# Sorted expert units: one transpose for two tiles' rows, and projection weights in a transfer of their own

## The diff under test

The joined weight table in DRAM now holds, for each expert, 64 rows with w1 and w2 side by side (1,024 bytes a row); w3 is read from the input itself. A tile's weights come in two transfers, one of 64 KB to one half of the partitions, one of 32 KB to all 128. Tiles alternate between the halves, and one transpose of a 128x128 block turns the rows of two tiles. The turn of unit g+1 is issued ahead of unit g's projections. A tile's h1 and h2 lie in one bank, so SiLU and the gating product run once for the even and once for the odd tiles, at half the width.

```diff
-        wcat = nc.dram_tensor("wcat", [E, P, WCOL], F32).ap()
+        wcat = nc.dram_tensor("wcat", [E, C, 2 * HID], F32).ap()
...
-                sp.dma_start(wcat[:, 0:C, 0:HID], a["w1"]).then_inc(s_cat, 16)
-                sp.dma_start(wcat[:, C:P, 0:HID], a["w2"]).then_inc(s_cat, 16)
-                sp.dma_start(wcat[:, :, HID:WCOL], a["w3"]).then_inc(s_cat, 16)
+                sp.dma_start(wcat[:, :, 0:HID], a["w1"]).then_inc(s_cat, 16)
+                sp.dma_start(wcat[:, :, HID:2 * HID], a["w2"]).then_inc(s_cat, 16)
...
-                        sp.dma_start(wtile[(TILES * b + i) % NWT], wcat[bass.ds(e, 1)].rearrange("o k n -> (o k) n")
-                                     ).then_inc(s_wt[g], 16)
+                        t = (TILES * b + i) % NWT
+                        sp.dma_start(w12[t // 2][HALF * (t % 2):HALF * (t % 2 + 1)],
+                                     wcat[bass.ds(e, 1)].rearrange("o k n -> (o k) n")).then_inc(s_wt[g], 16)
+                        sp.dma_start(w3t[t], a["w3"][bass.ds(e, 1)].rearrange("o k n -> (o k) n")).then_inc(s_wt[g], 16)
...
-                for i in range(UT):
-                    x = xg[b][piece][:, UT * u - ROWS_AT[piece] + i, :]
-                    for half in range(2):
-                        rows = slice(HALF * half, HALF * (half + 1))
-                        tr = pe.matmul(bank[g % 2][rows, P * i:P * (i + 1)], x, ident[:], start=True, stop=True)
+                at = UT * u - ROWS_AT[piece]
+                for q in range(UT // 2):
+                    tr = pe.transpose(bank[g % 2][:, P * q:P * (q + 1)], xg[b][piece][:, at + 2 * q:at + 2 * q + 2, :]
+                                      .rearrange("p i c -> p (i c)"), ident[:])
...
-                for i in range(UT):
-                    cols = slice(P * i, P * (i + 1))
-                    for half in range(2):
-                        rows = slice(HALF * half, HALF * (half + 1))
-                        mm = pe.matmul(bank[2 + 2 * half + g % 2][:, cols], wtile[(TILES * b + UT * u + i) % NWT][rows, 0:HID],
-                                       xturn[g % 2][rows, cols], start=True, stop=True)
+                for q in range(UT // 2):
+                    w = w12[(TILES * b + UT * u) % NWT // 2 + q]
+                    for part in range(2):
+                        for odd in range(2):
+                            rows = slice(HALF * odd, HALF * (odd + 1))
+                            mm = pe.matmul(bank[2 + 2 * odd + g % 2][:, P * (2 * part + q):P * (2 * part + q + 1)],
+                                           w[rows, HID * part:HID * (part + 1)], xturn[g % 2][rows, P * q:P * (q + 1)],
+                                           start=True, stop=True)
...
             for g in range(NBATCH * UNITS):
-                experts_in(g)
                 if g + 1 < NBATCH * UNITS:
                     turn_slots(g + 1)
+                experts_in(g)
...
-                act.activation(sil[g % 2], bank[2 + g % 2][:], ACT.Silu).then_inc(s_sil, 1)
+                for odd in range(2):
+                    act.activation(sil[g % 2][:, 2 * P * odd:2 * P * (odd + 1)], bank[2 + 2 * odd + g % 2][:, 0:2 * P],
+                                   ACT.Silu).then_inc(s_sil, 1)
...
-                dve.tensor_copy(xturn[g % 2], bank[g % 2][:]).then_inc(s_xT, 1)
+                dve.tensor_copy(xturn[g % 2][:, 0:2 * P], bank[g % 2][:, 0:2 * P]).then_inc(s_xT, 1)
...
-                dve.tensor_tensor(hidden[g % 2], sil[g % 2], bank[4 + g % 2][:], ALU.mult).then_inc(s_hid, 1)
+                for odd in range(2):
+                    cols = slice(2 * P * odd, 2 * P * (odd + 1))
+                    dve.wait_ge(s_sil, 2 * g + odd + 1)
+                    dve.tensor_tensor(hidden[g % 2][:, cols], sil[g % 2][:, cols], bank[2 + 2 * odd + g % 2][:, 2 * P:4 * P],
+                                      ALU.mult).then_inc(s_hid, 1)
```

More of the change, by code:

```diff
@@ L319, in build @@
         gst = gs[1][:].rearrange("p a b -> p (a b)")
[L320 to L323, removed]
+        w12 = [rtf[:, 2 * WCOL * i:2 * WCOL * i + 2 * HID] for i in range(NRT // 2)]
+        w12 += [gst[:, 2 * WCOL * i:2 * WCOL * i + 2 * HID] for i in range(NGT // 2)]
+        w12 += [t[:].rearrange("p k r d -> p (k r d)")[:, 2 * WCOL * i:2 * WCOL * i + 2 * HID]
+                for t in xdt for i in range((NWT - NRT - NGT) // 4)]
+        w3t = [rtf[:, 2 * WCOL * i + 2 * HID + C * j:2 * WCOL * i + 2 * HID + C * (j + 1)]
+               for i in range(NRT // 2) for j in range(2)]
+        w3t += [gst[:, 2 * WCOL * i + 2 * HID + C * j:2 * WCOL * i + 2 * HID + C * (j + 1)]
+                for i in range(NGT // 2) for j in range(2)]
+        w3t += [t[:].rearrange("p k r d -> p (k r d)")[:, 2 * WCOL * i + 2 * HID + C * j:2 * WCOL * i + 2 * HID + C * (j + 1)]
+                for t in xdt for i in range((NWT - NRT - NGT) // 4) for j in range(2)]
         dsil = [[emf[:, DCK * (2 * k + b):DCK * (2 * k + b + 1)] for b in range(2)] for k in range(2)]
@@ L820, in _ @@
             sp.wait_ge(s_pdone, NBLOCK)
-            sp.wait_ge(s_cat, 16 * 5)
+            sp.wait_ge(s_cat, 16 * 4)
             dense_weights()
@@ L1312, in experts_in @@
                 b, u = g // UNITS, g % UNITS
-                pe.wait_ge(s_wt[g], 16 * UT)
+                pe.wait_ge(s_wt[g], 2 * 16 * UT)
                 pe.wait_ge(s_xT, g + 1)
                 if g >= 2:
-                    pe.wait_ge(s_hid, g - 1)
-                for i in range(UT):
-                    cols = slice(P * i, P * (i + 1))
-                    for half in range(2):
-                        rows = slice(HALF * half, HALF * (half + 1))
-                        mm = pe.matmul(bank[2 + 2 * half + g % 2][:, cols], wtile[(TILES * b + UT * u + i) % NWT][rows, 0:HID],
-                                       xturn[g % 2][rows, cols], start=True, stop=True)
+                    pe.wait_ge(s_hid, 2 * (g - 1))
+                for q in range(UT // 2):
[6 more added lines that the diff above has]
+                                           start=True, stop=True)
                 mm.then_inc(s_hh, 1)
@@ L1326, in expert_out @@
                 b, u = g // UNITS, g % UNITS
-                pe.wait_ge(s_hid, g + 1)
+                pe.wait_ge(s_hid, 2 * (g + 1))
                 if g == 0:
@@ L1334, in expert_out @@
                 for i in range(UT):
-                    mm = pe.matmul(bank[6 + g % 2][:, C * i:C * (i + 1)], hidden[g % 2][:, P * i:P * (i + 1)],
-                                   wtile[(TILES * b + UT * u + i) % NWT][:, HID:WCOL], start=True, stop=True)
+                    mm = pe.matmul(bank[6 + g % 2][:, C * i:C * (i + 1)], hidden[g % 2][:, P * (2 * (i % 2) + i // 2):P * (2 * (i % 2) + i // 2 + 1)],
+                                   w3t[(TILES * b + UT * u + i) % NWT], start=True, stop=True)
                 mm.then_inc(s_yy, 1)
@@ L1780, in _ @@
                 if g >= 2:
-                    act.wait_ge(s_hid, g - 1)
-                act.activation(sil[g % 2], bank[2 + g % 2][:], ACT.Silu).then_inc(s_sil, 1)
+                    act.wait_ge(s_hid, 2 * (g - 1))
+                for odd in range(2):
+                    act.activation(sil[g % 2][:, 2 * P * odd:2 * P * (odd + 1)], bank[2 + 2 * odd + g % 2][:, 0:2 * P],
+                                   ACT.Silu).then_inc(s_sil, 1)
                 if g:
@@ L2259, in copy_turned @@
                     dve.wait_ge(s_hh, g - 1)
-                dve.tensor_copy(xturn[g % 2], bank[g % 2][:]).then_inc(s_xT, 1)
+                dve.tensor_copy(xturn[g % 2][:, 0:2 * P], bank[g % 2][:, 0:2 * P]).then_inc(s_xT, 1)
             def gate_hidden(g):
-                dve.wait_ge(s_sil, g + 1)
                 dve.wait_ge(s_hh, g + 1)
```

## What the kernel has to compute

```python
t = _to_tokens(x)                      # 2 x 2048 tokens, 64 features
h = _ln_t(t)
logits = h @ gate_w + gate_b           # 16 experts
top_probs, top_idx = top_k(softmax(logits), 2)
dispatch = sum(one_hot(top_idx) * top_probs / sum(top_probs))
h1 = einsum('bsd,edh->bseh', h, w1)    # w1, w2: 16 x 64 x 128
h2 = einsum('bsd,edh->bseh', h, w2)
out = einsum('bseh,eho->bseo', silu(h1) * h2, w3)   # w3: 16 x 128 x 64
t = t + einsum('bseo,bse->bso', out, dispatch)
```

## Where the time went without the edit

| | |
|---|---|
| timed, median of three | 1093.52 us |
| span of the profiled execution | 1085.8 us |
| PE / DVE / ACT / POOL busy | 955.8 / 850.2 / 780.4 / 350.1 us |
| `rt<-wcat` weight transfers, 96 KB each | 2.1 us to landing (median) |
| 128x128 transposes of float32 (L1090) | 384, 62.1 us busy |
| projections of units (L1321), one half's outputs | 160 matmul instructions, 23.0 us busy |

### Profiler output for the unedited kernel

One profiled execution on the slowest core, in us unless ns is written; L12 is line 12 of the kernel. 1 busy time (PEld: TensorE's weight loads), 2 busy tenths in 40 slices (PEclk: granted clock), 3 DMA queues, 4 the chain that ended last, 5 costly groups with the idle time before them and its releaser, 6 DMA issues.

```text
span 1085.8 us, 47657 instructions
## 1 busy us (share of the span) xinstructions
PE 955.8 (88%) x20374; PEld 563.1 (52%) x20374; DVE 850.2 (78%) x1362; ACT 780.4 (72%) x1520; POOL 350.1 (32%) x391
## 2 busy tenths in 40 slices
PE   4899888899888988898899989998899989799995
PEld 2455545555454544554555545554555545458862
DVE  5689787888977887888889878987698877775464
ACT  3788787887778877878878788887789876433331
POOL 8611131131221401311313223113123123575375
PEclk9899999999999999999999999999999999899997
DMA  3403101100111101011001011011011002256631
GB/s 76 152 16 101 33 16 36 42 17 15 23 35 34 38 3 33 17 36 43 17 15 32 25 34 38 3 35 34 17 42 37 15 15 81 62 144 171 155 76 40
DMA packets 111754, 50.36 MB, mean 46 GB/s; under 512 B 85752, under 2 KB 104504, under 8 KB 111544
## 3 DMA queue, kind: packets, MB, share of 16 engines
q1 hardware_dynamic: 98072, 41.54, 14.8%
q0 software_dynamic: 3072, 3.15, 1.1%
q10 hardware_dynamic: 10400, 2.62, 1.1%
HBM read 24.66 MB, written 10.49 MB: 32 GB/s over the span
## 4 chain that ended last, share of the span: by engine, by line
PE 50%; issue 17%; ACT 14%; DVE 12%; POOL 4%; DMA 1%; SPq 0%; ACTq 0%; DVEq 0%; POOLq 0%
PE ybank L1121 9%; PE ring L1026 8%; PE ring L1101 4%; PE ring L1060 4%; ACT em L1493 3%; PE oss L1136 3%; PE ring L1046 3%; DVE em L1939 3%; PE ring L978 2%; PE ring L1037 2%; PE oss L1139 2%; POOL xs L656 2%; DVE yt L1946 2%; POOL zs L656 2%; ACT gs L1575 2%
## 5 line engine op out<-in xcount | busy, mean ns | idle before, releaser
L1939 DVE TENSOR_TENSOR em<-em,gs 128x1536 f32<-128x1536 f32 (+1 forms) x192 | 300.3, 1583 | 11.5 <-ACT em L1493 10.7
L1493 ACT ACTIVATE em<-ring 128x512 f32<-128x512 f32 x480 | 248.8, 598 | 25.2 <-PE ring L1101 20.9
L1121 PE MATMUL ybank<-em,xdt 64*32 64x64 f32 (+1 forms) x12288 | 180.1, 237 | 26.5 <-issue 25.3
L1121 PEld LDWEIGHTS ybank<-em,xdt 64*32 64x32 f32 x12288 | 150.5, 105 | 88.1 <-issue 60.4
L597 POOL TENSOR_TENSOR ysq<-yg 128x512 f32<-128x512 f32 x72 | 84.5, 1173 | 279.3 <-DVE yg L1959 279.3
L1101 PE MATMUL ring<-rt,lt 128*64 128x512 bf16 x960 | 145.6, 392 | 20.2 <-ACT em L1493 11.7
L1967 DVE TENSOR_TENSOR on<-oss,rr 128x256 f32<-128x256 f32 x96 | 40.4, 421 | 79.3 <-ACT rr L1510 74.4
L604 POOL TENSOR_TENSOR x_t<-on,x_b 128x256 f32<-128x256 f32 x48 | 41.7, 869 | 182.1 <-DVE on L1967 182.1
L1946 DVE SCALAR_TENSOR_TENSOR yt<-xs,col,ybank 128x256 f32<-128x256 f32 x192 | 83.1, 474 | 21.2 <-PE ybank L1121 21.1
L1101 PEld LDWEIGHTS ring<-rt,lt 128*64 128x64 bf16 x960 | 44.4, 109 | 105.3 <-issue 41.3
L604 POOL TENSOR_TENSOR x_b<-on,x_b 128x256 f32<-128x256 f32 x48 | 35.0, 730 | 194.4 <-DVE on L1967 194.4
(11 more groups left out here) (311 smaller groups left out, 1816.2 us busy)
## 6 DMA issues: line engine op xcount, KB each, us to landing
x_b<-x_t SPq DMA_DIRECT2D x48, 128.0 KB
rt<-wcat SPq DMA_DIRECT2D x64, 96.0 KB, 2.1
cm<-bc SPq DMA_DIRECT2D x24, 224.0 KB, 2.6
rt<-lt SPq DMA_DIRECT2D x120, 24.0 KB
sorted_y<-yt ACTq DMA_DIRECT2D x10, 256.0 KB
sorted_x<-h_b SPq DMA_DIRECT2D x4, 512.0 KB, 4.4
cw<-in_L_conv_t_cw SPq DMA_DIRECT2D x6, 320.0 KB
cw<-in_L_conv_b_cw SPq DMA_DIRECT2D x6, 320.0 KB, 3.3
```

The source lines that it names most:

```text
L1121: mm = pe.matmul(ybank[QUAD * q:QUAD * (q + 1), ab, to:to + hi - lo], xdt[m % 2][rows, 8 * (i % 2) + 4 * first + q, r, :], em[rows, p % EM ...
L1493: emptied(act.activation(em[:, p % EM_SLOTS, :, HALF * j:HALF * (j + 1)], o.rearrange("p (h t) -> p h t", h=HEADS), ACT.Exp), "seg", n, i, ...
L1939: dve.tensor_tensor(e, e, gs[n % 2][:, i:i + 1, 0:wide].to_broadcast([P, HEADS, wide]), ALU.mult).then_inc(s_w, 1)
```

## On the chip

Slower: a run takes 4.2% more time than it did.

The changed kernel takes 1137.99 us (median of four runs, 1135.27 to 1146.67) beside 1093.17 us for the kernel before: the ratio is 1.0416, with a 95% interval of 1.0375 to 1.0457. It is slower by some 45 us.

What follows compares the result with a forecast made beforehand. SyncE's issuing was taken to set the end: 37.6 us more issues, slack used up first, put the second batch's gathers 21 us later, so 1093.5 + 21 = about 1115 us, 1101 to 1128 in 8 of 10 cases.

Steps and rivals of the forecast that it cites:

- SyncE's issuing of twice as many weight transfers: On SyncE's queue, 160 weight transfers instead of 80 add 37.6 us of issuing; slower by over 1% had chance 0.84.
- the price of an issue: On SyncE's queue, 0.47 us for each of 80 more weight transfers, from four issues in 1.88 us: 37.6 us more.
- the 9.5 us of waits: SyncE's waits for the scatters, 5.8 + 3.7 us, taken as slack used up first, leaving the last weights about 28 us later.
- batch 1's rows: Row loads behind three of batch 1's units' weights on SyncE, moved to about 1013 us, making batch 0's last product later.
- The last weights: End of SyncE's weight issues: about 28 us later, near 1058 us, landing 2.1 us on, near 1060.5 us.
- the second batch's gathers: GpSimd's gathers at the end: begin near 1069 instead of 1047.67 us and take 29 us, ending 21 us later.
- from the last weights' landing to the store: After the last weights land, projection, SiLU, product, output and copy were to take some 4 us.
- The store: After the last copy, ahead of the second batch's gathers: 4.16 us.
- the shorter turns: On TensorE, two 0.16 us transposes replace 1.02 us of turning, 0.7 us less per unit; alone, batch 0 about 7 us earlier.
- a wait of about 2 us for batch 1's rows: Before the first gathers, taken off TensorE's gain in the case where SyncE's slack covers the second transfers and the kernel takes 1088 us.

## Looking back

### Why the prediction was right on the side and too small

The prediction was 1115 us, in a range of 1101 to 1128; the time is 1137.99 us.

Right: that SyncE's issuing of twice as many weight transfers would set the end. After the change SyncE's queue issues from 939.16 to 1084.6 us with no wait, and TensorE waits 48.4 us for its transfers. With the split of each tile's transfer in two put into the old kernel, and nothing else changed, the kernel is slower by a ratio of 1.0261; with w3 brought by one transfer for four tiles, the changed kernel falls from 1.0416 to 1.0094, at the same bytes. Main cause: 160 issues instead of 80 on one queue that also carries the rows, worth some 27 us by the split in the old kernel, and each issue longer than before (0.446 and 0.479 us instead of 0.333 us), worth some 20 us by the run with the transfers widened to 128 partitions (below), of 45 us in all.

Wrong: the price of an issue. The prediction took 0.47 us for each of the 80 further transfers, the length of a row of four whole 128-partition transfers over four (such a row has three of the gaps between issues; from issue to issue it is 0.52 us), and left the 80 old ones as they were: 37.6 us. But the transfers that replaced them have another form. The one to 64 partitions holds SyncE for 0.479 us, where the old one took 0.333 us, and the w3 transfer behind it for 0.446 us. With the gaps a tile costs 1.29 us (1065.48 to 1066.77 us, from one tile's issue to the next), against about 0.5 us. The issues of the kernel before, as the first 28 in a row and as durations in ns (least, median, most):

```profile
937.30 23.68 SPq L780 DMA_DIRECT2D rt<-wcat  x28
```

```profile
L780 SPq DMA_DIRECT2D rt<-wcat x64: 332/333/1501, 937.3 to 1029.9; - x64
```

The stretch of issues grew from 93.0 us (937.30 to 1030.27) to 145.4 us (939.16 to 1084.6). That is 52.4 us more, and with the 9.5 us of waits that it swallowed, 62 us of work instead of 37.6. With the same two transfers widened to 128 partitions, issues were 0.333 us and the kernel took 1114.71 us, a ratio of 1.0230 to the kernel before that was run beside it: near the forecast, which had priced wide issues, and some 20 us less than the change as it was made. A row that was there beforehand hinted at it: the dense weights' loads to 64 partitions already took 0.444 us (median) to issue in the kernel before, as two of them show:

```profile
L767 SPq DMA_DIRECT2D rstd<-w_by_row x2: 444/444/445, 904.1 to 911.5; - x2
```

Moved with it: batch 1's rows were to be issued near 1013 us and were at 1031.74:

```profile
1031.74 1.79 SPq L795 DMA_DIRECT2D x_t<-sorted_x  x3
```

The last weights were to be issued near 1058 us and were at 1084.14, so the second batch's gathers, forecast near 1069, began at 1097.78.

Too small as well, and partly made up for: from the last weights' landing to the store the prediction allowed some 4 us. The trace has 7.7 us (1086.74 to 1094.47): 2.1 us of projections, 1.90 and 1.91 us of output products of the last two units, 1.4 us of dense work between them and 0.4 us of copy. The granted clock had gone down: in the windows of the changed kernel (time from start; length; busy and instructions of PE, weight loads, DVE, ACT, POOL; clock; DMA share; GB/s) TensorE does nothing in one of them, and its clock is 0.50, the level of 1.2 GHz; around the last units it is 0.52:

```profile
1010.00:1020.00 10.00, 4.15 (x48) 3.55 (x44) 3.06 (x7) 2.46 (x7) 0.00 (x0) 0.85 0.47 112
1020.00:1030.00 10.00, 0.00 (x0) 0.00 (x0) 0.00 (x0) 0.00 (x0) 0.00 (x0) 0.50 0.25 59
...
1080.00:1100.00 20.00, 16.74 (x89) 12.23 (x89) 5.38 (x15) 4.44 (x13) 1.92 (x2) 0.52 0.23 54
```

In the last units the output products of a unit took 1.90 us, where they took 1.03 us before. The store, at 2.57 instead of 4.16 us, gave 1.6 us back. The clock fell where TensorE waited. It lengthened this last part, by an estimated 2.7 us (projections of 2.1 instead of some 1.1 us, products of 1.9 instead of 1.03 us, twice); it did not delay the weights, since SyncE waited for nothing.

Shown in the trace, but not in the time: the shorter turns. The prediction gave them 0.7 us a unit and about 7 us for batch 0, less a wait of about 2 us for batch 1's rows. With SyncE relieved (the changed kernel with a unit's weights in three transfers and no lookup of the experts) the two transposes of a unit took 0.23 to 0.44 us in the chain that ended last, where a unit's turn took 1.02 us before. The stretch from the first expert numbers to the first gather was 6.5 us shorter in the profiled execution, a wait of 2.3 us for batch 1's rows included. But the timed ratio of that kernel, 0.9965 (0.9933 to 0.9997), can't be told from the 0.9999 (0.9970 to 1.0028) of the kernel before with its weights in one transfer a unit, so that the gain reaches the end is not shown. In the change as it was made, nothing of it is left, since TensorE only waits longer.

The same windows show DMA shares of 0.47 and 0.25 while TensorE starves, so the DMA engines are not full there. The Trainium skill, "Perfetto Trace Analysis", What "DMA-bound" means, tells apart a limit of the DMA engines and one of the issuing sequencer, whose track is then solid with transfers; the trace agrees with the second in that SyncE's queue never waits, at 6.54 us for a unit of four tiles; but its issues fill only 3.69 of these, and register work and gaps the rest. "DMA: Bandwidth & Descriptors" of the Trainium skill, Rules for kernel authors, advises against two transfers to disjoint partition halves and for one of 128 partitions; no run here joins two such transfers into one. What the runs show is nearby: the same number of transfers, with those to 64 partitions widened to 128, gives a ratio of 1.0230 instead of 1.0416, and what differs there is the time of the issue.

### What to carry to other kernels

Count the issues on each queue, with their lengths and the register loads between them, before a transfer is split: here a queue that waited in only 9.5 of 93 us had no room for a second transfer per tile. Price a new transfer by a row of the same form (partitions, row length), not by the one that it replaces: here 0.479 and 0.446 us instead of 0.333 us an issue. And look at what stands behind it on the queue: the rows of batch 1 needed no more time themselves, they only stood behind longer work.

### What the runs showed of the hardware that was not expected

- An issue on SyncE took 0.333 us (median) for one tile's transfer of 32, 64 or 96 KB to 128 partitions, with rows of 256, 512 or 768 bytes, and 0.469 to 0.479 us for 64 KB to 64 partitions with rows of 1,024 bytes.
- The issue behind such a narrow transfer is longer too: 0.446 us instead of 0.333 us for the same 32 KB of w3 to 128 partitions.
- It made no difference to an issue whether successive transfers read one tensor in DRAM or two in turn (0.333 us in both).
